# The last expert rows of a routed feed-forward block in four token orders in place of three

### What is the reference?

```python
x = x + 0.5 * _L0_ffn_ref(_layernorm(x), Wr, br, W1, b1, W2, b2)
x = x + _L0_attn_ref(_layernorm(x), Wq, Wk, Wv, Wo, qn_w, kn_w)
x = x + 0.5 * _L0_ffn_ref(_layernorm(x), Wr, br, W1, b1, W2, b2)

def _L0_ffn_ref(x, Wr, br, W1, b1, W2, b2):      # E = 8 experts, H = 512
    scores = jnp.einsum('bsd,de->bse', x, Wr) + br
    _, topk_idx = jax.lax.top_k(scores, 2)
    indicator = jax.nn.one_hot(topk_idx, E, dtype=scores.dtype).sum(-2)
    weights = jax.nn.softmax(jnp.where(indicator > 0, scores, -jnp.inf), axis=-1)
    for i in range(E):
        xi = x * indicator[..., i:i + 1]
        h = jax.nn.relu(jnp.einsum('bsd,dh->bsh', xi, W1[i]) + b1[i])
        out = out + (jnp.einsum('bsh,hd->bsd', h, W2[i]) + b2[i]) * weights[..., i:i + 1]
```

### What does the change do?

In the second pass, the row counts are kept at three token tiles (16, 26, 30) in place of two (16, 24), so that the final group's expert tiles are laid out in four pieces: tokens below tile 16, below 26, below 30, and the rest. The tables of the plan have 4 x 8 segments in place of 3 x 8. The closing sums go in parts of 16, 10, 4 and 2 token tiles in place of 16, 8, 4 and 4; the load of the second part stands three expert tiles later; 22 token tiles are summed between the expert tiles in place of 24, the last six of them beside expert tiles 37 and 38. The stores of the first two parts stand behind the loads of parts 3 and 4. A small scratch tile (`rst`) now shares memory with `w_rows`.

```diff
-LEVELS = ((8, 16), (16, 24))
+LEVELS = ((8, 16), (16, 26, 30))
+DEPTH = max(len(levels) for levels in LEVELS)
...
-SEGS = GROUPS * E
+DEEP = DEPTH + 1
+SEGS = DEEP * E
...
+        self.pieces = len(LEVELS[f]) + 1 if self.final else g + 1
...
-    near, far = LEVELS[f]
-    if t < near:
+    if t < LEVELS[f][0]:
         return ENDS[f][1] + E
-    if t < far:
-        return 2 * far * P // ST + E - 1 + max(0, FIRST[1].start + FIRST[1].tiles - far if f == 0 else 0)
+    for level in LEVELS[f][1:]:
+        if t < level:
+            return 2 * level * P // ST + E - 1 + max(0, sum(SIZES[f][:-1]) - level)
     return NST
...
-PARTS = ([range(BT * c, BT * (c + 1)) for c in range(BATCH)], [range(0, 16), range(16, 24), range(24, 28), range(28, 32)])
-LOAD_AT = ((27, None, None, None), (28, 32, None, None))
+PARTS = ([range(BT * c, BT * (c + 1)) for c in range(BATCH)], [range(0, 16), range(16, 26), range(26, 30), range(30, 32)])
+LOAD_AT = ((27, None, None, None), (28, 35, None, None))
...
-CLOSED = 24
+CLOSED = 22
...
-        beside[1][29 + t // 3 if t < 16 else 35 + (t - 16) // 2].append(("close", t, None))
+        beside[1][29 + t // 3 if t < 16 else 37 + (t - 16) // 3].append(("close", t, None))
...
+            def store(c):
+
+                at = slice(PARTS[1][c][0], PARTS[1][c][-1] + 1)
+                sp.wait_ge(combined, TILES + at.stop)
+                sp.dma_start(ov[:, at, :], X[:, at, :]).then_inc(out_done, 16)
...
                 for c in range(len(PARTS[f])):
                     if LOAD_AT[f][c] is None:
                         fetch(c)
+                        if f:
+                            store(c - 2)
...
             experts(1)
-            ov = out.rearrange("b (n p) d -> p (b n) d", p=P)
-            for tiles in PARTS[1]:
-
-                at = slice(tiles[0], tiles[-1] + 1)
-                sp.wait_ge(combined, TILES + at.stop)
-                sp.dma_start(ov[:, at, :], X[:, at, :]).then_inc(out_done, 16)
+            store(2)
+            store(3)
...
             def plan_tiles(ph, link):
 
                 G = PHASES[ph]
-                J, W = G.g + 1, (G.g + 1) * E
+                J, W = G.pieces, G.pieces * E
...
             def assign(ph, link):
 
                 G = PHASES[ph]
-                n, W = G.count, (G.g + 1) * E
+                n, W = G.count, G.pieces * E
```

More of the change, by code:

```diff
@@ L466, in build @@
         place = sb("place", [P, GT, E])
-        known = sb("known", [P, 2 + GROUPS, E])
-        bound_i = sb("bound_i", [P, GROUPS, E], I32)
-        bound = sb("bound", [P, GROUPS + 1, E])
+        known = sb("known", [P, DEPTH + GROUPS, E])
+        bound_i = sb("bound_i", [P, DEEP, E], I32)
+        bound = sb("bound", [P, DEEP + 1, E])
         left = sb("left", [P, SEGS])
@@ L513, in build @@
         rs = sb("rs", [P, BT, 2 * HEADS])
-        rst = sb("rst", [P, BT, 2 * HEADS])
+        rst = w_rows[:, 0:2, :].rearrange("p a (t h) -> p (a t) h", h=2 * HEADS)
         qh = sb("qh", [P, 2, 2 * D])
@@ L666, in _ @@
                 sp.dma_start(part(xs_dram, E * CAP + i * ST), blank).then_inc(spare_in, 16)
+            ov = out.rearrange("b (n p) d -> p (b n) d", p=P)
+            def store(c):
+                at = slice(PARTS[1][c][0], PARTS[1][c][-1] + 1)
+                sp.wait_ge(combined, TILES + at.stop)
+                sp.dma_start(ov[:, at, :], X[:, at, :]).then_inc(out_done, 16)
             def experts(f):
@@ L752, in _ @@
             pool.iota(ecap_i[:, :], pattern=[[CAP, E]], base=0, channel_multiplier=0)
-            pool.iota(etile_i[:, :], pattern=[[0, GROUPS], [CAP // ST, E]], base=0, channel_multiplier=0)
+            pool.iota(etile_i[:, :], pattern=[[0, DEEP], [CAP // ST, E]], base=0, channel_multiplier=0)
             link(pool.iota(pos_i[:, :], pattern=[[1, NPOS]], base=0, channel_multiplier=0))
@@ L936, in place_rows @@
                         dve.tensor_tensor(known[:, j, :], rows[:, level - G.start, :], ecap[:, :], ALU.subtract)
-                ins = dve.tensor_tensor(known[:, 2 + G.g, :], rows[:, n, :], ecap[:, :], ALU.subtract)
+                ins = dve.tensor_tensor(known[:, DEPTH + G.g, :], rows[:, n, :], ecap[:, :], ALU.subtract)
                 link(ins if G.final else dve.tensor_copy(run[:, 0, PAD, :], rows[:, n, :]))
@@ L947, in plan_tiles @@
                     dve.tensor_scalar(bound_i[:, 0:J - 1, :], known[:, 0:J - 1, :], float(ST - 1), None, ALU.add)
-                link(dve.tensor_scalar(bound_i[:, J - 1, :], known[:, 2 + G.g, :], float(ST - 1 if G.final else 0),
+                link(dve.tensor_scalar(bound_i[:, J - 1, :], known[:, DEPTH + G.g, :], float(ST - 1 if G.final else 0),
                                        None, ALU.add))
@@ L967, in plan_tiles @@
                 if G.final:
-                    link(dve.tensor_tensor(fill_f[:, :], known[:, 2 + G.g, :], ecap[:, :], ALU.add))
+                    link(dve.tensor_tensor(fill_f[:, :], known[:, DEPTH + G.g, :], ecap[:, :], ALU.add))
                     link(dve.tensor_copy(fill_at[:, :], fill_f[:, :]))
```

### What does the profiler show before the change?

One profiled execution on the slowest core, in us unless ns is written; L12 is line 12 of the kernel. 1 busy time (PEld: TensorE's weight loads), 2 busy tenths in 40 slices (PEclk: granted clock), 3 DMA queues, 4 the chain that ended last, 5 costly groups with the idle time before them and its releaser, 6 DMA issues.

```text
span 932.8 us, 16514 instructions
## 1 busy us (share of the span) xinstructions
PE 797.6 (86%) x5445; PEld 422.7 (45%) x5445; DVE 460.4 (49%) x1739; ACT 748.7 (80%) x1019; POOL 339.2 (36%) x405
## 2 busy tenths in 40 slices
PE   3629999988688988889889888999889879999992
PEld 3527888866521222222222222222212268888881
DVE  7576322465557385323655545434443457422463
ACT  1417888845489989999999999999999947888881
POOL 3677777535601120000210002100570424775552
PEclk9999999999889999999999999999999979999996
DMA  8423433312101000000000000005111012432424
GB/s 248 116 81 87 129 90 84 114 36 68 31 19 46 2 1 1 2 1 1 2 1 2 1 1 2 1 5 177 39 53 26 30 41 59 128 92 81 149 81 136
DMA packets 65098, 52.78 MB, mean 57 GB/s; under 512 B 7846, under 2 KB 58839, under 8 KB 65008
## 3 DMA queue, kind: packets, MB, share of 16 engines
q1 hardware_dynamic: 55920, 34.73, 13.5%
q0 software_dynamic: 9088, 16.94, 5.6%
HBM read 29.56 MB, written 23.90 MB: 57 GB/s over the span
## 4 chain that ended last, share of the span: by engine, by line
PE 52%; ACT 21%; DVE 13%; issue 10%; POOL 1%; DMA 1%; ACTq 0%; SPq 0%; POOLq 0%; DVEq 0%
ACT arena L1357 21%; PE psum L1429 13%; PE psum L1442 12%; PE psum L1532 10%; PE psum L1518 4%; PE psum L1461 3%; PE psum L1494 2%; PE psum L1408 2%; PE psum L1417 2%; PE psum L1472 1%; PE psum L1489 1%; DVE oT L1051 1%; DVE X L1004 1%; POOL chosen_y L777 1%; PE psum L1467 1%
## 5 line engine op out<-in xcount | busy, mean ns | idle before, releaser
L1357 ACT ACTIVATE arena<-psum 128x1024 f32<-128x1024 f32 x512 | 474.4, 1126 | 23.9 <-PE psum L1518 23.6
L1532 PE MATMUL psum<-arena,V 128*16 128x512 f32 x2048 | 270.5, 600 | 14.4 <-DVE oT L1051 13.8
L769 POOL DMA_INDIRECT sorted_x<-XN,dest x128 | 124.4, 972 | 147.0 <-DVE dest L932 109.2
L1330 ACT ACTIVATE arena<-psum,arena 128x256 f32<-128x256 f32 x312 | 138.4, 474 | 32.2 <-PE psum L1429 32.0
L1429 PE MATMUL psum<-arena 128*128 128x256 f32 x624 | 153.1, 390 | 1.6 <-ACT arena L1322 0.9
L1442 PE MATMUL psum<-arena 128*128 128x256 f32 x624 | 150.4, 384 | 0.0
L1518 PE MATMUL psum<-weights 32*128 32x512 f16 x1024 | 101.9, 388 | 43.9 <-ACT arena L1357 38.9
L777 POOL DMA_INDIRECT chosen_y<-own,y_at x108 | 105.8, 980 | 81.2 <-DVE own L1028 56.0
L1429 PEld LDWEIGHTS psum<-arena 128*128 128x128 f32 x624 | 115.7, 196 | 16.5 <-DVE arena L1021 2.3
L1442 PEld LDWEIGHTS psum<-arena 128*128 128x128 f32 x624 | 115.0, 194 | 13.9
L786 POOL TENSOR_TENSOR sq<-qk 128x256 f32<-128x256 f32 x32 | 19.8, 618 | 221.1 <-DVE V L1105 221.1
(11 more groups left out here) (174 smaller groups left out, 761.8 us busy)
## 6 DMA issues: line engine op xcount, KB each, us to landing
xs<-sorted_x SPq DMA_DIRECT2D x78, 130.0 KB, 2.2
weights<-chosen_y SPq DMA_DIRECT2D x5, 1024.0 KB, 5.3
weights<-in_L_ffn_W_dram SPq DMA_DIRECT2D x2, 2048.0 KB, 8.9
weights<-in_L_ffn_W_dram SPq DMA_DIRECT2D x16, 256.0 KB, 6.4
sorted_x<-zeros SPq DMA_DIRECT2D x23, 130.0 KB, 5.4
X<-in_L_attn_x_dram SPq DMA_DIRECT2D x8, 256.0 KB, 4.3
sorted_x<-XN,dest POOLq DMA_INDIRECT x128, 2.3
weights<-chosen_y SPq DMA_DIRECT2D x1, 2048.0 KB, 8.4
```

What stands on the lines that cost most here:

```text
L769: pool.indirect_dma_start(xs_dram, bass.IndirectOffsetOnAxis(ap=dest[:, k, i:i + 1], axis=0), XN[:, i, :], None).then_inc(scattered[G.g], 16)
L1330: act.activation(hid[:, N % 2, c, :], bank[c][:, 0:ST], ACT.Relu, bias=wbuf[:, N % 2, B1_AT + c:B1_AT + c + 1]).then_inc(relu_done, 1)
L1357: act.activation(probs[:, u % PSLOTS, :], psum[:, at:at + 2, :].rearrange("p b n -> p (b n)"), ACT.Exp, scale=UNSCALE).then_inc(exp_done, 1)
L1532: mm = pe.matmul(bank[6][32 * j:32 * j + VW, :], V[:, b % 2, c, 4 * g + j, :], probs[:, u % PSLOTS, j % 2 * 512:(j % 2 + 1) * 512], start= ...
```

### How fast was the old version?

| what | us |
|---|---|
| time, median of 3 runs | 937.12 (935.63 to 937.48) |
| the profiled execution's own time | 934.6 |
| its span in the profile | 932.8 |
| TensorE (PE) busy | 797.6 (86%) |
| ScalarE (ACT) busy | 748.7 (80%) |
| VectorE (DVE) busy | 460.4 (49%) |

### Did it help?

About level: a run takes 0.26% less time than it did.

The changed kernel took 935.48 us (median of 20 runs, 932.09 to 936.87), beside 937.58 us for the kernel before (20 runs). The ratio is 0.9974, with a 95% interval of 0.9966 to 0.9982: faster by 0.26%, or 2.4 us of 937.58. The profiled execution took 932.09 us, with a span of 930.3 us.

The account below looks back on a forecast made before the run. TensorE was taken to bound the stage where the plan is made. A gain of 4.7 us at the tail less 0.9 us for the plan made -3.8 us, so 933.3 us, between 931.6 and 935.9 us.

Parts of the forecast that it names:

- a gain of 4.7 us at the end: Tail after the last expert tile: its end was to move from 932.8 to 928.1 us.
- The main cause of the gain: Closing part 3: waits for only 37 expert tiles, leaving four sums (1.3 us) behind the last load.
- The cost on VectorE: Final group's plan: five wide operations grow from 0.70 to about 0.88 us, all 0.9 us charged to TensorE.
- the longer plan ahead of them has slack: Planning between expert tiles: the longer plan itself was to cost nothing; only the wide operations were charged, 0.9 us.
- then run while the last two expert tiles finish: Tail: part 3's load and the 1 MB store overlap the last two expert tiles, after a scatter landing by 914 us.
- the collision: Near 914.5 us: 1 MB store meets last scatters and part 3 load at 348 GB/s, each landing some 3 us later.
- its slower side: Last two expert tiles: late transfers plus a TensorE stall, 3 us each, giving about 939.3 us; slower had chance 0.07.
- The other half of that slower case: Last two expert tiles: the larger plan and sums squeezed in there stall TensorE by 3 us more.
- A term that was mis-sized the other way: Very end of the kernel: the last store of 128 KB takes 3.0 us, plus 0.3 us for gaps.

### Why was the prediction right, and where it was not?

The time was forecast as 933.3 us, from a gain of 4.7 us at the end and a cost of 0.9 us. The measured time is 935.48 us: faster, as forecast, inside the range of 931.6 to 935.9, but with 2.1 us gained (937.58 to 935.48; 2.4 by the ratio) and not 3.8. Half a microsecond of the distance is the kernel before, which stood at 937.12 us in three runs and at 937.58 in twenty.

**The main cause of the gain held.** With a fourth order of tokens, the rows of token tiles 26 to 29 are complete once 37 of the 39 expert tiles are done, so their load, their sums and the 1 MB store run while the last two expert tiles are computed and scattered. Behind the last load, sixteen sums (5.29 us) became four (1.39 us), and the load itself fell from 3.69 to 2.89 us. With the fourth order alone taken away, all parts and stores left as changed, the kernel took 937.50 us, ratio 0.9990 (0.9976 to 1.0004) to the kernel before, and the end lay 14.1 us behind the last scatter where the changed kernel has 11.0. (There the last load also stood behind the 1 MB store, so the 3.1 us are those of the order and of that place together.)

**The cost on VectorE held, to a hundredth.** Five wide operations of the plan's assignment were to grow from 0.70 to 0.88 us, with all 0.9 us passed on to TensorE, as VectorE had no slack there. Over the stretch that holds them TensorE's work came 0.91 us later, and without the fourth order 0.91 us earlier again. That the longer plan ahead of them has slack held too: VectorE's wait for TensorE behind it shrank from 0.63 to 0.48 us. The Trainium skill, "VectorE: DVE Perf Modes", section "The TRN2 errata — SBUF-src ops pay a fixed extra latency per instruction", gives (N + 151) / 0.96 ns for an fp32 `tensor_tensor` add of N elements; by that an estimate is 707 ns for 528 elements and 891 ns for 704. The trace agrees, with 0.70 to 0.71 us and 0.88 to 0.89 us, for the three operations on two tensors and for the two reductions alike.

**The step that failed: the load of part 3 (token tiles 26 to 29) and the 1 MB store "then run while the last two expert tiles finish", with the last load still issued 2.45 us behind the last scatter.** The forecast carried that issue over unchanged, at 920.45 us, and kept the collision for its slower side only. In fact the scatter and the store meet. The last scatter lands in 4.08 us in place of 2.13 (4.12 in a second profile), and the load waits for it: 1.95 us lost. The other half of that slower case, a stall of TensorE among the last expert tiles, did not come: from the plan's assignment to the last scatter it took 116.93 us before and 116.98 after. Four runs pin the loss on the store. With the 1 MB store issued some 16 us sooner the scatter landed in 2.17 and 2.16 us, and with all stores at the very end in 2.17 us, each time with the 512 KB load still where the change has it; with half of the store in the gap it took 2.92 us. The size fits the rate: the load and the store are 1.5 MB, at about 350 GB/s some 4.5 us (an estimate); in the profile the engines were busy at about that rate from 917.5 to 921 us and empty by 922.75, and the scatter started at 919.33. The Trainium skill, "DMA: Bandwidth & Descriptors", section "Issuing engines are not separate DMA queues", says that transfers issued from SyncE and from GpSimd run on the same 16 DMA engines and interleave, and its section "Queues, rings and completion order" that a transfer's completion signal lands only after every earlier write of that DMA engine, across its queues. The first is what the runs show, a store from SyncE's queue delaying a scatter from GpSimd's; by the second a scatter is not done before the writes of the store that its DMA engines had made earlier. The profiles agree: the 1 MB store landed at 923.1 us and the scatter at 923.4, and with half of the store in the gap it was 924.9 and 925.4; but no run here tells this from plain queueing.

**A term that was mis-sized the other way.** For the last store of 128 KB, 3.0 us, with 0.3 us of gaps, were estimated; 2.29 us were measured from the last sum to the end, 1.0 us less (the transfer itself took 1.8 us). That this made up for half of the 1.95 us is luck, as the two errors have nothing to do with each other in the forecast. The terms behind the last scatter's start thus sum to 2.45 + 3.0 + 1.3 + 3.0 + 0.3 = 10.05 us in the forecast and to 4.40 + 2.89 + 1.39 + 2.29 = 10.97 us in the profile. The end gave 14.80 - 10.97 = 3.8 us, not 4.7, and the cost of 0.9 leaves 2.9. The timed runs show 2.1 by the medians and 2.4 by the ratio (1.7 to 3.2 us over its interval), so the profile's account lies within what they allow.

**Was the store well placed?** It was not free, but by the profiles it paid. With all stores left behind all loads the scatter was quick again, and yet the last 128 KB landed in 4.4 us in place of 1.8, and from the last scatter to the end it took 12.4 us against 11.0. The timed ratios to the kernel before, 0.9979 with all stores last and 0.9974 for the change, do not separate the two. With the store issued some 16 us earlier the kernel took 934.11 us beside 935.88 us for the changed kernel on the same chip (ratios 0.9956 and 0.9977 to the kernel before, with overlapping intervals). By the profiles little of that is explained: 0.7 to 0.8 us were saved behind the last scatter's start, and 0.4 to 0.5 us lost ahead of it, while the store and the first closing load ran beside the expert tiles. With half of the store early and half in the gap, 10.3 us were left behind the last scatter's start too, without that loss, and the kernel took 933.83 us (ratio 0.9961, 0.9944 to 0.9978). Which of the three orders is fastest is not settled.

### What carries over to other kernels?

A transfer moved off the end into a gap is free only if nothing on the path to the end uses the DMA engines in that gap: sum the bytes that will be in flight, divide by the rate that the trace shows, and see which small transfer with a waiter starts before they have drained. A large store whose data have long been ready can be issued sooner, or in pieces, to keep its bytes out of that gap; but look what it meets there instead, here 0.4 to 0.5 us among the expert tiles.

A finer split of the last work pays by what no longer waits for the last piece, here up to 3.1 us; its cost stands elsewhere, here 0.9 us in the planning, and has to be read at the engine whose slack is gone.

### What did the runs show of the hardware?

- A scatter of 128 rows from GpSimd landed 2.1 to 2.2 us after its start with the DMA engines quiet, 2.9 us with 512 KB of load and 512 KB of store ahead of it, and 4.1 us with 512 KB of load and 1 MB of store.
- The load of token tiles 26 to 29 and the 1 MB store together moved about 350 GB/s (slices of 0.25 us reach 365); in the stretch near 903 us that holds the first closing load and no store, a slice reached 381. Four stores of 2 MB together, issued one behind another, stretched the last one of 128 KB from 1.8 to 4.4 us.
- With the 1 MB store issued early, SyncE's queue waited 1.4 to 1.5 us for TensorE's queue at the end of the program, where it otherwise waited 0.2 us (0.7 us with half the store early). TensorE's last matmul had ended some 13 us before the end (917.1 of 929.9 us in one profile). What its queue did was not found.
